# Thirteen of sixteen value projections of a second attention, made in an earlier stage

**Profile.** How to read it: one execution, slowest core, us unless ns; L and a number is a source line. 1 busy time by engine, 2 the same in 40 slices (tenths; PEclk the granted TensorE clock), 3 DMA queues, 4 the chain that set the end, 5 groups by cost and what they waited for, 6 DMA issues and landing times.

```text
span 1110.6 us, 16562 instructions
## 1 busy us (share of the span) xinstructions
PE 928.4 (84%) x5794; PEld 598.3 (54%) x5794; DVE 885.2 (80%) x1751; ACT 645.1 (58%) x1063; POOL 172.5 (16%) x289
## 2 busy tenths in 40 slices
PE   2766777778787876879997899999999999999755
PEld 1543222234454543445555677777777777777433
DVE  5968799999999999994552578788878887888496
ACT  0558666777766866773442555555555555555533
POOL 5440011100100111011231011111111111111022
PEclk8869555578887988888998999999999999999887
DMA  4400599999999999998003000000000000000000
GB/s 152 166 1 0 98 171 171 169 182 182 180 167 169 172 181 163 183 180 221 0 1 114 1 1 1 1 1 1 1 1 1 1 1 1 1 1 1 1 10 29
DMA packets 277682, 85.37 MB, mean 77 GB/s; under 512 B 266848, under 2 KB 274272, under 8 KB 277344
## 3 DMA queue, kind: packets, MB, share of 16 engines
q1 hardware_dynamic: 273712, 78.40, 37.7%
q10 hardware_dynamic: 3888, 5.91, 1.6%
HBM read 16.14 MB, written 1.05 MB: 15 GB/s over the span
## 4 chain that ended last, share of the span: by engine, by line
PE 49%; DVE 30%; issue 9%; ACT 6%; POOL 3%; DMA 1%; ACTq 0%; DVEq 0%; POOLq 0%
DVE arena L1115 24%; PE PS L670 11%; PE PS L649 9%; PE PS L659 5%; PE PS L626 5%; PE PS L681 5%; ACT arena L784 3%; PE PS L591 2%; PE PS L597 2%; PE PS L637 2%; POOL arena L365 1%; PE PS L520 1%; PE PS L479 1%; PE PS L411 1%; DMA arena<-in_x 1%
## 5 line engine op out<-in xcount | busy, mean ns | idle before, releaser
L1115 DVE TENSOR_SCALAR_CACHE_REDUCE arena<-PS,arena 128x1024 f32<-128x1024 f32 x256 | 330.0, 1311 | 26.8 <-PE PS L479 10.4
L851 ACT ACTIVATE arena<-arena 128x2048 int16<-128x2048 f32 x128 | 256.5, 2004 | 107.4 <-POOL arena L306 107.2
L479 PE MATMUL PS<-arena 128*128 128x512 bf16 x512 | 202.5, 487 | 86.4 <-DVE arena L1115 83.9
L926 ACT ACTIVATE arena<-arena 128x512 f32<-128x512 f32 x128 | 92.6, 724 | 171.4 <-DVE arena L1269 171.4
L649 PE MATMUL PS<-arena 128*128 128x512 f32 x256 | 133.3, 603 | 0.0
L670 PE MATMUL PS<-arena 128*128 128x256 f32 x512 | 127.1, 391 | 1.3 <-ACT arena L936 1.3
L479 PEld LDWEIGHTS PS<-arena 128*128 128x128 bf16 x512 | 33.3, 103 | 169.1 <-DVE arena L1115 164.6
L670 PEld LDWEIGHTS PS<-arena 128*128 128x128 f32 x512 | 92.3, 189 | 31.4 <-ACT arena L936 21.1
L343 POOL TENSOR_TENSOR arena<-arena 128x2 f32<-128x2 f32 x64 | 44.6, 697 | 379.0 <-DVE arena L1253 379.0
L492 PEld LDWEIGHTS PS<-arena 128*128 128x128 f16 x2048 | 76.3, 101 | 49.5 <-issue 29.5
L1266 DVE SCALAR_TENSOR_TENSOR arena<-PS,arena 128x512 f32<-128x512 f32 x128 | 95.7, 748 | 2.8 <-PE PS L649 1.9
(11 more groups left out here) (171 smaller groups left out, 1332.0 us busy)
## 6 DMA issues: line engine op xcount, KB each, us to landing
arena<-in_ctxT SPq DMA_DIRECT2D x4, 512.0 KB, 10.8
arena<-arena SPq DMA_TRANSPOSE x128, 4.5
arena<-in_Wq SPq DMA_DIRECT2D x1, 2048.0 KB, 7.4
arena<-in_Wo SPq DMA_DIRECT2D x1, 2048.0 KB, 12.9
arena<-in_x ACTq DMA_DIRECT2D x1, 1024.0 KB, 9.6
arena<-in_Wg SPq DMA_DIRECT2D x1, 1024.0 KB, 5.3
arena<-in_Wu SPq DMA_DIRECT2D x1, 1024.0 KB, 7.9
arena<-in_Wd SPq DMA_DIRECT2D x1, 1024.0 KB, 11.2
```

What stands on the lines that cost most here:

```text
L479: last = nc.tensor.matmul(bank(2 * half + n), QT[:, u, :], kT[:, (u % H0) // 2, half * 1024 + n * 512:half * 1024 + (n + 1) * 512], start= ...
L851: nc.scalar.activation(e16[:, u % 4, :], nS[:, u % 2, :], ACT.Exp, bias=nb1[:, u % 2:u % 2 + 1], scale=-1.0, accum_out=sA[:, u:u + 1]).the ...
L926: nc.scalar.activation(sE[:, j % 2, :], sS[:, j % 2, :], ACT.Exp, bias=st[:, 260 + j % 4:261 + j % 4], accum_out=st[:, 264 + j % 4:265 + j ...
L1115: V.tensor_scalar(nS[:, u % 2, half * 1024:(half + 1) * 1024], PS[:, 2 * half:2 * half + 2, :].rearrange("p a b -> p (a b)"), nsq[:, u:u + ...
```

**Old kernel.**

| what | value |
|---|---|
| time, median of 3 (lowest, highest) | 1112.52 us (1110.85, 1113.27) |
| the profiled execution: its time, its span | 1112.51 us, 1110.6 us |
| PE, DVE, ACT busy over the span | 928.4, 885.2, 645.1 us |
| stretch 240 to 300 us: PE, DVE, ACT busy, granted clock | 47.39, 57.19, 45.96 us, 0.86 |
| stretch 180 to 240 us: the same | 45.63, 56.88, 42.56 us, 0.65 |
| stretch 520 to 560 us (40 us): the same | 39.80, 22.21, 16.55 us, 1.00 |
| all L1115 (DVE, 128x1024, x256) | 330.0 us busy, mean 1311 ns |
| all L851 (ACT, 128x2048, x128) | 256.5 us busy, mean 2004 ns |

**Reference program.**

```python
x = x + tanh(g_xattn[0]) * L0_xattn(layernorm(x), ctx)   # 16 heads of 16, all 2048 context rows
x = x + tanh(g_ffn[0])   * L0_ffn(layernorm(x))
x = x + tanh(g_xattn[1]) * L1_xattn(layernorm(x), ctx, mask)
x = x + tanh(g_ffn[1])   * L1_ffn(layernorm(x))
...
# in L1_xattn: 4 groups of keys and values, 128 wide, from the same ctx
k = (encoder_hidden_states @ Wk + bk).reshape(b, se, NKV, HD).transpose(0, 2, 1, 3)
v = (encoder_hidden_states @ Wv + bv).reshape(b, se, NKV, HD).transpose(0, 2, 1, 3)
```

**Change tried.** Each value projection is two matmuls in the source, one for each half of the 256 contracted columns. For context blocks 0 to 12 they are now made in two successive steps of the first attention, in a PSUM bank of the feed-forward slots, and copied by ScalarE one step later; blocks 13 to 15 stay in the stage of 16 turns. New waits on `v1_b` keep the feed-forward slots off a bank before that copy.

```diff
@@ -204,6 +204,14 @@
         def ffn0_slots(S):
             return [(b, S - 34 - 32 * b) for b in range(NB) if 0 <= S - 34 - 32 * b < 38]
 
+        V1_EARLY = 13
+        v1_slots = {}
+        for kb, S, k in [(0, 20, 0), (1, 24, 1)] + [(4 * b + 2 + i, 34 + 32 * b + s0, k) for b in range(NB - 1)
+                                                    for i, (s0, k) in enumerate(((5, 1), (22, 1), (24, 0), (31, 1)))]:
+            if kb < V1_EARLY:
+                v1_slots[S] = (kb, 0, k)
+                v1_slots[S + 1] = (kb, 1, k)
+
         LAST_SLOT = 34 + 32 * (NB - 1) + 38
 
         q_mm, q_T, q_ss, q_ms, q_r = (sem(n) for n in ("q_mm", "q_T", "q_ss", "q_ms", "q_r"))
@@ -504,6 +512,7 @@
                     pe.wait_ge(on_Ts, b + 1)
                     if b:
                         pe.wait_ge(ct_used, b)
+                        pe.wait_ge(v1_b, min(4 * b + 2, V1_EARLY))
                 for c in range(NC):
                     last = nc.tensor.matmul(ffn0_bank(S, 1)[:, a * D:(a + 1) * D], onT[:, c, a * P:(a + 1) * P], Wp[:, c, :],
                                             start=(c == 0), stop=(c == NC - 1))
@@ -514,6 +523,8 @@
 
                 if k == 0:
                     pe.wait_ge(xn_Ts, b + 1)
+                    if j == 0:
+                        pe.wait_ge(v1_b, min(4 * b + 3, V1_EARLY))
                     if j >= 2:
                         pe.wait_ge(c_g, HB * b + j - 1)
                 for c in range(NC):
@@ -524,19 +535,41 @@
 
             def contract(S, b, a, j0):
                 pe.wait_ge(c_p, HB * (b + 1))
+                pe.wait_ge(v1_b, min(4 * b + 4, V1_EARLY))
                 for j in range(j0, j0 + 3):
                     last = nc.tensor.matmul(ffn0_bank(S, 1)[:, a * D:(a + 1) * D], hT[:, j, a * P:(a + 1) * P], w2T[:, j, :],
                                             start=(j == 0), stop=(j == HB - 1))
                 if (a, j0) == (1, 3):
                     last.then_inc(ct_y, 1)
 
+            def value_columns(S):
+
+                kb, c, k = v1_slots[S]
+                if c == 0:
+                    if kb == 0:
+                        pe.wait_ge(ld_w1, 32)
+                    if kb >= 2:
+                        b, i = (kb - 2) // 4, (kb - 2) % 4
+                        if i == 0:
+                            pe.wait_ge(pr_used, b + 1)
+                        elif i < 3:
+                            pe.wait_ge(c_g, HB * b + 4 + i)
+                        else:
+                            pe.wait_ge(ct_used, b + 1)
+                last = nc.tensor.matmul(ffn0_bank(S, k), ctxT[:, c, kb * P:(kb + 1) * P], Wv1[:, c, :], start=(c == 0), stop=(c == NC - 1))
+                if c:
+                    last.then_inc(v1_mm, 1)
+
             def ffn0(S):
 
+                if S in v1_slots:
+                    value_columns(S)
                 for b, s in ffn0_slots(S):
                     if s == 0:
                         pe.wait_ge(o_used, 2 + 4 * (b + 1))
                         if b:
                             pe.wait_ge(c_g, HB * b)
+                        pe.wait_ge(v1_b, min(4 * b + 1, V1_EARLY))
                         columns(S, ON[:, 2 * b:2 * b + 2, :], on_T)
                     elif s in (2, 3):
                         project(S, b, s - 2)
@@ -591,12 +624,12 @@
                     last = nc.tensor.matmul(bank(t % 2), ctxT[:, c, t * P:(t + 1) * P], Wk1[:, c, :],
                                             start=(c == 0), stop=(c == NC - 1))
                 last.then_inc(k1_mm, 1)
-                if t >= 2:
+                if t >= V1_EARLY:
                     pe.wait_ge(v1_b, t - 1)
-                for c in range(NC):
-                    last = nc.tensor.matmul(bank(2 + t % 2), ctxT[:, c, t * P:(t + 1) * P], Wv1[:, c, :],
-                                            start=(c == 0), stop=(c == NC - 1))
-                last.then_inc(v1_mm, 1)
+                    for c in range(NC):
+                        last = nc.tensor.matmul(bank(2 + t % 2), ctxT[:, c, t * P:(t + 1) * P], Wv1[:, c, :],
+                                                start=(c == 0), stop=(c == NC - 1))
+                    last.then_inc(v1_mm, 1)
                 ffn0(NU + 2 * t)
                 ffn0(NU + 2 * t + 1)
                 if t:
@@ -865,6 +898,10 @@
 
             def ffn0(S):
 
+                if S - 1 in v1_slots and v1_slots[S - 1][1]:
+                    kb, c, k = v1_slots[S - 1]
+                    act.wait_ge(v1_mm, kb + 1)
+                    nc.scalar.activation(v1[:, kb, :], ffn0_bank(S - 1, k), ACT.Copy).then_inc(v1_b, 1)
                 for b, s in ffn0_slots(S):
                     if s == 1:
                         columns(S, b, onT, on_T, on_Ts)
@@ -888,8 +925,9 @@
                                      ACT.Copy, scale=st[:, 198:199]).then_inc(k1_ev, 1)
 
             for t in range(NK):
-                act.wait_ge(v1_mm, t + 1)
-                nc.scalar.activation(v1[:, t, :], bank(2 + t % 2), ACT.Copy).then_inc(v1_b, 1)
+                if t >= V1_EARLY:
+                    act.wait_ge(v1_mm, t + 1)
+                    nc.scalar.activation(v1[:, t, :], bank(2 + t % 2), ACT.Copy).then_inc(v1_b, 1)
                 ffn0(NU + 2 * t)
                 ffn0(NU + 2 * t + 1)
                 act.wait_ge(k1_b, t + 1)
```

**Predicted.** TensorE was taken to bound the stage of 16 turns, VectorE the 128 steps before it. 14 us off in the turns and 5 us on in the steps made 9 us faster, 1103.5 us, range 1096 to 1111 us.

**Outcome.** New time over old: 0.9886, so faster.

The changed kernel takes 1099.43 us (median of 4 runs, 1098.27 to 1100.83) against 1111.74 us (4 runs): ratio 0.9886, 95% interval 0.987 to 0.9901, so 12.3 us faster by the medians, 11 to 14.5 us by the interval. The profiled execution took 1098.27 us, the fastest of the four; its span is 1096.4 us against 1110.6 us.

The account below looks back on a forecast made before the run.

Parts of the forecast that it names:

- Main cause: Stage of 16 turns: TensorE bounds, busy 39.80 of 40 us; thirteen value projections of 1.72 us leave its path.
- The six turns with a hidden projection give nearly 1.7 us each, 10 us: Stage of 16 turns: TensorE stays the bound at 1.72 + 1.73 + 0.66 us, so these six give 10 us.
- the 0.66 of the prediction's row: Stage of 16 turns: time in us taken for the transposes in a turn's TensorE sum and in the loop.
- The seven other turns give 5 us, since the loop of key projection, bias add, norm and transposes takes over: Turns without hidden projection: loop of 3.8 us and more, against some 4.3 before; 1 to 2 us or 0.4 each.
- the 22.4 us removed: Stage of 16 turns: thirteen value projections of 1.72 us taken off the path, of which not all comes back.
- less about 1 us for a clock that may fall once TensorE idles there: Stage of 16 turns: about 1 us taken off the 15 us gain for a lower granted clock.
- 26 pieces cost the steps 5 us: The 128 steps: 26 half projections; a third at half clock cost 10 us at most, halved to 5 by waits and clock.
- the forecast 1.72 and 1.1 us: The 128 steps at half clock: a piece takes 1.72 us, and the second score pair comes about 1.1 us late for VectorE.
- a forecast 15 less 1: Stage of 16 turns: 15 us gain, less about 1 for the clock, so 14 us off.

**Why the prediction was right, and where its terms were off.**

Forecast were 1103.5 us, 1096 to 1111, and 9 us gained. Measured were 1099.4 us and 12.3 us gained.

**Main cause: right.** In the stage of 16 turns before the second attention TensorE was the bound, and thirteen value projections of 1.72 us each stood in its path. The stage went from 77.4 to 61.1 us, key projection to key projection. With all sixteen projections put back into the turns, beside the early ones, the kernel took 1112.8 us against 1111.6 us before: the gain was gone.

**"The six turns with a hidden projection give nearly 1.7 us each, 10 us": right.** They fell from 5.60 to 3.88 us, 10.3 us in all, and 3.88 us is TensorE's own sum: 1.72 + 1.73 + 0.44 us, as transposes right behind other matmuls take 0.44 us, not the 0.66 of the prediction's row.

**"The seven other turns give 5 us, since the loop of key projection, bias add, norm and transposes takes over": right in sum, and in its loop for three of the seven.** They gave 4.6 us. In turns 3, 5 and 12 the loop made 3.76 us of a turn, of 1.72, 0.69, 0.69 and 0.66 us. Turn 2 stayed bound by TensorE and gave 1.72 us. Turns 1 and 4 ended on a longer way, which the prediction did not name: VectorE's residual and norm work for the feed-forward part, then the sum of squares, GpSimd's power and the norm of the keys. Turns 0 and 1 together gave 2.03 us, and turn 4 became 0.34 us longer. With the transposes put one turn later, a turn without feed-forward work took 2.15 us, and the whole kernel 1093.6 us. So of the 22.4 us removed these thirteen turns gave 14.9, and the loop kept back much of the other 7.5: that one edit shortened the stage by 4.7 us, although a stretch of half clock cost one of its turns 1.7 us.

**Missed: turn 13.** The prediction counted nothing outside those thirteen turns. Turn 13 gave 1.36 us although it kept its own value projection. ScalarE's square of turn 12's keys, on which turn 13's transposes wait, had stood behind a copy that waited for the value projection. With the matmuls left in place and only the copies dropped, turn 13 gave the same 1.36 us, the stage was 1.7 us shorter, and the kernel took 1108.9 us.

**Mis-sized: "less about 1 us for a clock that may fall once TensorE idles there".** In the changed kernel the granted clock was 1.00 (2.4 GHz) from 480 to 574 us. So the term measured nothing here, but two other kernels show such a fall. With the projections left out altogether and nothing added to the steps the clock was 0.93 from 514 to 534 us and 0.97 from 534 to 574 us, and the turns took 3.0 us more than in the changed kernel. With the transposes one turn later the clock fell to half for 3.4 us at 533.6 us and cost 1.7 us.

**Mis-sized: "26 pieces cost the steps 5 us".** At half clock (1.2 GHz) a piece took 1.92 us and kept VectorE waiting 1.01 us, near the forecast 1.72 and 1.1 us. But only five of 26 pieces took 1.91 or 1.92 us, and the clock gave much back: 0.94 against 0.86 in the stretch from 240 to 300 us, 1.00 against 0.83 from 480 to 520 us. VectorE's steps took 2.7 us longer and the stage started only 1.75 us later. In the two other kernels with the same pieces in the steps these took 1.4 and 3.6 us longer than before, so the cost is a few us and not one number. The whole kernel with the thirteen projections left out took 1098.9 us, the same as with them in the steps (ratios to before 0.9889 and 0.9886, with overlapping intervals): net, the moved work cost nothing that four runs of each, with intervals of about 1.7 us either way, could measure. The Trainium skill, "TensorE: Matmul & The Clock Gate", section "What's actually happening", says that the throttled state is the default and activity releases it; these traces agree, with 1.00 against 0.82 from 480 to 514 us, where the two kernels differ by the added pieces.

In sum the stage gave 16.3 us for a forecast 15 less 1, and the steps took 1.75 for a forecast 5. Both misses go the same way, so none hid the other, and the gain came out larger than forecast: the profiled spans differ by 14.2 us, the medians by less, 12.3.

**What to carry to other kernels.**

A filler on an engine with idle time inside a stage that another engine bounds can cost less than its slot, or nothing, if it also keeps TensorE's clock up; price it by a run that leaves the work out, since that run showed the net cost here (1098.9 us, against 1099.4 us with the work moved). When work is taken out of a loop turn, add up the next loop at once: here key projection, bias add, norm and transposes made 3.76 us of each of three turns without a hidden projection, and starting the transposes a turn later shortened the stage by another 4.7 us. Look also for what else stands on those engines in single turns: one turn grew by 0.34 us, because VectorE had other work to do before the norm. And look at what stands in an engine's queue behind the wait that goes away: the copy that left ScalarE freed a turn whose own matmuls had not changed.

**What the runs showed of the hardware that was not expected.**

The clock's pattern came back from kernel to kernel. All three kernels without early pieces (the one before, the one with thirteen projections left out, the one with only the copies left out) had a half-clock stretch of 10.2 us at 491.5 to 492.2 us and one of 3.4 us near 512 us; all three with early pieces (the changed one, the one with all projections in the turns as well, the one with the transposes later) had none between 459 and 533 us. In the changed kernel the 26 pieces, about 27 us of added TensorE work (26 times 0.86, five at double), cut the half-clock time between 230 and 512 us from 85.3 us to 46.6 us.

After the last key projection the same instructions took 521.2 to 521.7 us in three kernels (the one before, the changed one, the one with the projections in both places) and 519.6 to 519.9 us in the other three. The first three had a second half-clock stretch of 3.4 us soon after the start of the second attention, the others not. The same window of the changed kernel and of the one with projections dropped (PEclk is the third number from the end):

```profile
604.20:607.60 3.40, 3.40 (x9) 2.19 (x8) 1.56 (x4) 0.60 (x1) 0.00 (x0) 0.51 0.00 0
```

```profile
604.20:607.60 3.40, 2.07 (x10) 1.52 (x11) 2.40 (x6) 1.41 (x3) 0.00 (x0) 1.00 0.00 0
```

So differences of 1 to 2 us between these kernels can be where the clock's half-clock stretches fall, and not the edit. They also vary from run to run of one kernel: over the 19 runs of the kernel before, the mean granted clock lay between 0.870 and 0.887 and the time between 1109.2 and 1115.8 us, the longest at the lowest clock.
